# A decoder layer on eight cores: rounding moved to GpSimd, softmax biases to ScalarE, half-size weight loads, TensorE fillers and new instruction lists

## The chip, the cores and the metric

The kernel runs on one Trainium2 chip, on 8 cores, each with one batch element of its own; the cores don't talk to each other. The metric is device time in microseconds (us) of the slowest core. In the profile PE is TensorE's matmuls, PEld its weight loads, DVE is VectorE, ACT is ScalarE, POOL is GpSimd and SP is SyncE, whose queue issues the DMAs.

## The reference

Per core, on a 256x256 token block `x` (float32):

```python
x = x + attn(layernorm(x))     # returns its input plus the mean over 16 heads; K Q^T, triu, softmax; only the diagonal of attn is used on the values
x = x + einsum('bsd,sod->bso', layernorm(x), ctx[itok])     # one of 8 matrices per token
h = layernorm(x)               # then a feed-forward block in fake NVFP4
gate, up = nvfp4_linear(h, gate_w), nvfp4_linear(h, up_w)
x = x + nvfp4_linear(silu(gate) * up, down_w)
# nvfp4_linear: per 16 values a scale (amax / 6, rounded to e4m3), then quotients rounded to e2m1, for activations and weights
```

## The kernel before, in words

The 256 tokens are two halves of 128 (`h` or `half`, 0 and 1). Everything lies in SBUF for the whole run. Each engine has one list of calls, written by hand at the end of its block; an engine works through its list in order and waits on semaphores for the others, so the lists set the order of the work. There is no planner.

**Loading.** SP issues `x`, then four groups of key and query weights (`wkq`, 512 KB each) with `gate_w` and `up_w` (1 MB each) behind the first and the second group, then `down_w`, the value weights and the context matrices. DVE takes the block maxima of a whole weight matrix as it lands (`weight_amax`, line 859), TensorE spreads them over the partitions (`spread_maxima`, line 638), and DVE works out the block scales (`weight_scales`, lines 871 to 907) and the first quotients (`weight_quotients`, line 913).

**Weight quantisation.** It goes on through the attention in six chunks of 128x1024: quotients (DVE for chunks 0 to 3, POOL for 4 and 5, line 342), a squared term and a base added by ACT (`weight_magic`, lines 474 and 476), two rounding additions by POOL (`weight_round`, lines 353 and 356), a clip by DVE (`weight_clip`, line 916), the scale by POOL (`weight_scale`, line 365), a transposing DMA.

**Attention.** TensorE projects keys and queries (`project`, line 581), forms scores (line 611), takes the diagonal (line 620) and projects values. ACT copies scores out of PSUM (lines 439 and 450), DVE masks them and takes row minima (`softmax`, lines 849 and 852) and multiplies the minima into the bias of the exponential (line 855), ACT runs the exponentials with that bias (lines 444 and 455). The first attention half to finish is half 1. Then come the values scaled by the attention diagonal (`scale_values`, line 968), the output projection (`project_values`, line 671), and `add_attention` (line 973).

**Cross layer.** LayerNorm: DVE forms mean and variance (lines 830 to 832), POOL the reciprocal root (line 304), DVE the shift (line 840), ACT normalises (line 424). TensorE transposes (line 677) and multiplies with all eight context matrices, two at a time (`cross`, line 689, four steps per half), and DVE picks each token's matrix (`select_layers`, line 982).

**Feed-forward.** DVE scales and rounds the activations (`x_scales`, `quantise_x`), TensorE runs `gate_up` (line 714), ACT the silu (line 497), DVE the product (`hidden_product`, line 1010), the block maxima (line 1015), the scales, the quotients (`hidden_quotients`, line 913, in place in PSUM), and behind ACT's squared term (`hidden_magic`, line 485) two rounding operations and a clip (`hidden_round`, lines 928, 929, 916). The scale (`hidden_scale`) is on POOL for three of the four pieces (line 371) and on DVE for the last (line 1034). TensorE transposes (line 723) and runs `down` (line 735), DVE adds (line 1038).

Before its first real work TensorE runs nine 128x128 float32 matmuls of the identity with itself (line 742).

## Time and profile before

| | before |
|---|---|
| median of 3 runs | 125.29 us (123.53 to 125.61) |
| the profiled execution's own time | 123.51 us |
| its span on the slowest core (core 5) | 121.7 us |
| spans of the 8 cores | 118.7 to 121.7 us |
| busy share of PE, DVE, ACT, POOL | 74%, 75%, 46%, 52% |
| instructions of PE, DVE, ACT, POOL | 370, 206, 130, 87 |
| DMA | 11.62 MB, mean 95 GB/s |

The span runs from the first to the last instruction of a core; the 1.8 us between it and the execution's own time lie around it. A busy share is an average over stages with different limits, so the stages below are read from the timelines. A float32 matmul with a 128-column weight appears as two records.

### The profile page before, as it was taken

To read this page: it belongs to the slowest core of one execution; us is meant where nothing else is said; L and a number is where in the kernel's file an instruction comes from. 1 tells how busy PE (TensorE), PEld (TensorE's weight loads), DVE (VectorE), ACT (ScalarE), POOL (GpSimd) and SP (SyncE) were. 2 spreads that over 40 slices of the span, in tenths; PEclk is the share of its full clock that TensorE was granted. 3 is DMA by queue.
4 is the path that set the end of the run, shared out by engine and by line. 5 is a ranking of instruction groups with operands and counts; after the bars stand their busy time and mean duration, and the time that the engine had idled before them with its cause. 6 is when DMAs were issued, how large, how long until landed. Compare 5 with 4: busy or idle time off the path is not lost.

```text
span 121.7 us, 1289 instructions; the slowest of 8 cores (118.7 to 121.7 us)
## 1 busy us (share of the span) xinstructions
PE 89.8 (74%) x370; PEld 58.9 (48%) x370; DVE 91.5 (75%) x206; ACT 56.1 (46%) x130; POOL 63.1 (52%) x87
## 2 busy tenths in 40 slices
PE   3977856999999799969769989539998019002671
PEld 3955636788688588748333347314432003001430
DVE  0513557999999889899789777447496999999961
ACT  4013010367974999999297700075007423403330
POOL 6672220172899992019499299884926000603510
PEclk9999888578888888888866888885788755855566
DMA  3899999999800000000400400044001200040001
GB/s 80 211 285 323 315 323 345 350 323 331 293 16 3 0 3 5 0 0 0 86 1 0 86 0 0 0 86 86 0 0 38 48 3 5 0 86 0 0 23 63
DMA packets 8359, 11.62 MB, mean 95 GB/s; under 512 B 6560, under 2 KB 6816, under 8 KB 7456
## 3 DMA queue, kind: packets, MB, share of 16 engines
q1 hardware_dynamic: 8352, 11.54, 32.3%
q8 instruction: 3, 0.05, 0.1%
q14 instruction: 4, 0.03, 0.1%
HBM read 9.70 MB, written 0.26 MB: 82 GB/s over the span
## 4 chain that ended last, share of the span: by engine, by line
DVE 44%; PE 33%; DMA 11%; issue 4%; ACT 3%; POOL 1%; SPq 1%; DVEq 0%
PE bank L689 16%; DMA ffn_raw<-up_w 11%; PE bank L581 5%; DVE w_y L913 5%; DVE T L849 4%; DVE w_s L859 4%; PE bank L671 3%; DVE row_min L852 3%; DVE kq L929 2%; PE bank L611 2%; DVE bank L928 2%; DVE h_s L1015 2%; DVE bank L913 2%; DVE bank L1010 2%; ACT xn L424 2%
## 5 line engine op out<-in xcount | busy, mean ns | idle before, releaser
L689 PE MATMUL bank<-ctx_sb,xn2T 128*128 128x512 f32 x32 | 20.2, 795 | 0.9 <-ACT xn2T L489 0.9
L581 PE MATMUL bank<-xnT,wkq_raw 128*128 128x256 f32 x64 | 18.5, 453 | 1.7 <-DMA wkq_raw<-wkq 1.1
L365 POOL TENSOR_TENSOR ffn_raw<-ffn_raw,w_s 128x512 bf16<-128x512 bf16 x12 | 12.7, 1077 | 12.3 <-DVE ffn_raw L916 12.3
L581 PEld LDWEIGHTS bank<-xnT,wkq_raw 128*128 128x128 f32 x64 | 14.3, 228 | 5.0 <-DMA wkq_raw<-wkq 1.5
L353 POOL TENSOR_TENSOR w_y<-w_y,w_m 128x512 f32<-128x512 f32 x12 | 13.6, 1154 | 5.6 <-ACT w_m L476 5.6
L356 POOL TENSOR_TENSOR ffn_raw<-w_y,w_m 128x512 bf16<-128x512 f32 x12 | 14.6, 1235 | 0.0
L333 POOL TENSOR_TENSOR kq_prod<-kq 128x256 f32<-128x256 f32 x8 | 6.0, 746 | 14.7 <-ACT kq L506 14.7
L689 PEld LDWEIGHTS bank<-ctx_sb,xn2T 128*128 128x128 f32 x32 | 7.8, 253 | 10.9 <-issue 9.1
L859 DVE TENSOR_REDUCE w_s<-ffn_raw 128x128 f32<-128x2048 f32 x3 | 6.8, 2281 | 7.6 <-DMA ffn_raw<-gate_w 4.8
L506 ACT ACTIVATE kq<-bank 128x512 f32<-128x512 f32 x8 | 4.8, 596 | 16.3 <-PE bank L581 16.3
L982 DVE SCALAR_TENSOR_TENSOR res<-bank,layer_sel,res 128x256 f32<-128x256 f32 x16 | 7.7, 482 | 4.6 <-PE bank L689 4.3
L723 PE MATMUL bank<-ident_b,kq 128*128 128x128 bf16 x16 | 2.3, 290 | 10.1 <-POOL kq L371 9.4
L671 PE MATMUL bank<-wo_sb,vT 128*128 128x256 f32 x32 | 8.8, 439 | 0.6 <-DVE vT L968 0.6
L581 PE MATMUL bank<-xnT,wv_raw 128*128 128x256 f32 x32 | 9.2, 445 | 0.0
L849 DVE SCALAR_TENSOR_TENSOR T<-T,bank 128x512 f32<-128x512 f32 x12 | 7.8, 679 | 1.3 <-ACT T L450 0.8
L611 PE MATMUL bank<-kq 64*128 64x256 f32 (+1 forms) x64 | 8.1, 390 | 0.7 <-DVE T L849 0.7
L444 ACT ACTIVATE T<-T,row_bias 128x256 f32<-128x256 f32 x16 | 8.0, 505 | 0.7 <-DVE row_bias L855 0.7
L671 PEld LDWEIGHTS bank<-wo_sb,vT 128*128 128x128 f32 x32 | 7.0, 222 | 2.5 <-issue 1.1
L342 POOL TENSOR_TENSOR w_y<-ffn_raw,w_s 128x1024 f32<-128x1024 f32 x2 | 4.0, 1984 | 7.6 <-DVE w_s L879 7.6
L852 DVE TENSOR_REDUCE row_min<-T 128x2 f32<-128x512 f32 (+1 forms) x12 | 7.6, 674 | 0.0
L581 PEld LDWEIGHTS bank<-xnT,wv_raw 128*128 128x128 f32 x32 | 6.8, 222 | 1.0
L913 DVE SCALAR_TENSOR_TENSOR w_y<-ffn_raw,sc,w_s 128x1024 f32<-128x1024 f32 x4 | 7.2, 1815 | 0.0
(142 smaller groups left out, 176.8 us busy)
## 6 DMA issues: line engine op xcount, KB each, us to landing
wkq_raw<-wkq SPq DMA_DIRECT2D x4, 512.0 KB, 12.6
ctx_sb<-ctx_t SPq DMA_DIRECT2D x2, 1024.0 KB, 26.1
ffn_raw<-gate_w SPq DMA_DIRECT2D x1, 1024.0 KB, 9.5
ffn_raw<-up_w SPq DMA_DIRECT2D x1, 1024.0 KB, 14.0
ffn_raw<-down_w SPq DMA_DIRECT2D x1, 1024.0 KB, 17.4
wv_raw<-wv_down SPq DMA_DIRECT2D x1, 1024.0 KB, 19.3
wo_sb<-wv_up SPq DMA_DIRECT2D x1, 1024.0 KB, 21.8
x_all<-x SPq DMA_DIRECT2D x1, 258.0 KB, 3.0
```

What stands on the lines that cost most here:

```text
L353: nc.gpsimd.tensor_tensor(y[i], y[i], m[i], ALU.add).then_inc(w_sum, 1)
L356: last = nc.gpsimd.tensor_tensor(q[i], y[i], m[i], ALU.subtract)
L365: last = nc.gpsimd.tensor_tensor(blocks_of(q), blocks_of(q), spread(s8), ALU.mult)
L444: e = nc.scalar.activation(T0[:, u % 4, i], T0[:, u % 4, i], ACT.Exp, bias=row_bias[:, 0, h:h + 1], scale=-EXP_SCALE, accum_out=row_sum[:, ...
L581: m = nc.tensor.matmul(dst, w[:, c], xnT[:, c], start=(c == 0), stop=(c == EC - 1))
L611: nc.tensor.matmul(banks[j][:, i * n:(i + 1) * n], kq[rows, k, 0, S - n if half else 0:S if half else P], kq[rows, k, 1, S - n:S], start=( ...
L671: m = nc.tensor.matmul(delta_ps[h], vT[:, p, half_rows(h)], wo_sb[:, p], start=(p == 0), stop=(p == PAIRS - 1))
L689: m = nc.tensor.matmul(y_ps[h][q % 2], xn2T[:, h, c], ctx_sb[:, 2 * q:2 * q + 2, c], start=(c == 0), stop=(c == EC - 1))
L849: nc.vector.scalar_tensor_tensor(flat(t), flat(t), 0.0, sc_bank(half, u)[:], ALU.is_equal, ALU.subtract).then_inc(t_ready[half], 1)
L852: nc.vector.tensor_reduce(row_min[:, half, heads(u)], t, AX.X, ALU.min).then_inc(min_ready[half], 1)
L859: step(nc.vector.tensor_reduce(w_s[:, n, 0], blocks_of(ffn_raw[:, n]), AX.X, ALU.max, apply_absolute_value=True))
L913: return nc.vector.scalar_tensor_tensor(blocks_of(y), blocks_of(src), col(ratio), spread(inv), ALU.mult, ALU.mult)
```

## The change

- `gate_w`, `up_w` and `down_w` are each loaded by two DMAs of half the size, with a semaphore each, and `weight_amax` takes each half as it lands.
- The bias multiplication of the softmax goes from DVE to ACT (`row_biases`); six calls are placed in ACT's list.
- The LayerNorm shift of the second and third LayerNorm goes from DVE to POOL, right behind the reciprocal root.
- For half 1 of the gated products the quotients go to SBUF (`h_y`, in the space of `vT`) instead of back to PSUM; ACT adds the base by a second operation (`hidden_magic`); POOL does the two rounding additions (`hidden_round`), DVE only the clip (`hidden_clip`). Half 0 stays as it was.
- TensorE gets fillers, `keep_busy(n)`: n matmuls of the identity with itself into a part of a bank that nobody reads: 2 ahead of `project(0)`, 2 ahead of `transpose_xn2(1)`, 8 ahead of `transpose_xn2(0)`, 28 ahead of `transpose_x(0)` and 18 ahead of `transpose_hidden(1, 1)`.
- The lists of ACT, POOL, DVE and TensorE are reordered.

```diff
+        h_y = vT[:].rearrange("p k s -> p (k s)")[:, 0:I].rearrange("p (j i) -> p j i", j=2)
...
+        w_in = [[sem(f"{n}_in{f}") for f in range(2)] for n in ("gate", "up", "down")]
...
-            for g in range(GROUPS):
+            def group(g):
                 sp.dma_start(wkq_raw[:, g], wkq[g]).then_inc(wkq_in[g], 16)
-                if g < 2:
-
-                    sp.dma_start(ffn_raw[:, g].rearrange("p (c h) -> p c h", h=E), (gate_w, up_w)[g]).then_inc(w_in[g], 16)
-            sp.dma_start(ffn_raw[:, 2].rearrange("p (c i) -> p c i", i=I), down_w).then_inc(w_in[2], 16)
+
+            def ffn(n, f):
+                rows = slice(f * IC // 2, (f + 1) * IC // 2)
+                if n < 2:
+                    sp.dma_start(ffn_raw[:, n, chunk(n, f)].rearrange("p (c h) -> p c h", h=E), (gate_w, up_w)[n][:, rows]).then_inc(w_in[n][f], 16)
+                else:
+                    sp.dma_start(ffn_raw[:, n, chunk(n, f)], down_w[:, f]).then_inc(w_in[n][f], 16)
+
+            group(0)
+            ffn(0, 0)
+            ffn(0, 1)
+            group(1)
+            ffn(1, 0)
+            ffn(1, 1)
+            group(2)
+            group(3)
+            ffn(2, 0)
+            ffn(2, 1)
...
+                if i > 0:
+                    pool.wait_ge(ln_ready[i][h], 1)
+                    nc.gpsimd.tensor_scalar(ln_shift[:, i, h:h + 1], ln_mv[:, i, h, 0:1], ln_rstd[:, i, h:h + 1], -1.0, ALU.mult, ALU.mult).then_inc(ln_shifted[i][h], 1)
...
+            def hidden_round(j):
+
+                cols = slice(j * HALF_I, (j + 1) * HALF_I)
+                pool.wait_ge(h_m_ready, j + 1)
+                nc.gpsimd.tensor_tensor(h_y[:, j], h_y[:, j], h_m[:, 1, cols], ALU.add).then_inc(h_sum, 1)
+                pool.wait_ge(h_sum, j + 1)
+                nc.gpsimd.tensor_tensor(h_q[:, 1, cols], h_y[:, j], h_m[:, 1, cols], ALU.subtract).then_inc(h_rounded, 1)
...
             nc.gpsimd.tensor_copy(ident_b[:], ident[:]).then_inc(const_done, 1)
             rstd(0, 0)
             rstd(0, 1)
-            find_layers()
             product(0)
+            attention_residual()
             product(1)
             product(2)
             product(3)
-            attention_residual()
             product(4)
+            weight_round(0)
             product(5)
-            weight_round(0)
+            weight_round(1)
             product(6)
-            weight_round(1)
+            weight_round(2)
             product(7)
-            weight_round(2)
+            find_layers()
             weight_quotients(4)
+            weight_round(3)
+            rstd(1, 1)
+            weight_quotients(5)
             weight_scale(0)
-            rstd(1, 1)
-            weight_round(3)
             weight_scale(1)
             weight_round(4)
-            weight_quotients(5)
+            weight_scale(2)
             rstd(2, 1)
-            weight_scale(2)
             rstd(1, 0)
             weight_scale(3)
             weight_round(5)
             weight_scale(4)
             rstd(2, 0)
             weight_scale(5)
+            hidden_round(0)
             hidden_scale(1, 0)
+            hidden_round(1)
             hidden_scale(1, 1)
             hidden_scale(0, 0)
...
 
+            def row_biases(half, m):
+
+                act.wait_ge(min_ready[half], 2 * m + 2)
+                n = H // (4, 2)[half]
+                nc.scalar.mul(row_bias[:, half, n * m:n * m + n], row_min[:, half, n * m:n * m + n], EXP_SCALE).then_inc(bias_ready[half], 1)
+
             def exp0(u):
                 act.wait_ge(bias_ready[0], u // 2 + 1)
...
                 cols = slice(j * HALF_I, (j + 1) * HALF_I)
-                nc.scalar.activation(h_m[:, h, cols], up_ps[h][j][:], ACT.Square, scale=ROOT).then_inc(h_m_full[h], 1)
+                nc.scalar.activation(h_m[:, h, cols], h_y[:, j] if h else up_ps[h][j][:], ACT.Square, scale=ROOT).then_inc(h_m_full[h], 1)
+                if h == 1:
+                    act.wait_ge(h_m_full[h], j + 1)
+                    nc.scalar.activation(h_m[:, h, cols], h_m[:, h, cols], ACT.Identity, bias=base_col[:]).then_inc(h_m_ready, 1)
 
             def copy_xn2T(h):
...
             project(2)
+            copy_head_rows()
             project(3)
-            copy_head_rows()
             copy_scores0(0)
             project(4)
+            weight_magic(0)
             copy_scores0(1)
             project(5)
-            weight_magic(0)
+            row_biases(0, 0)
             weight_magic(1)
-            project(6)
             copy_scores1(0)
             copy_scores1(1)
+            copy_scores0(2)
+            project(6)
             exp0(0)
...
-            exp0(1)
             copy_attnT(1)
+            weight_magic(3)
             copy_scores0(4)
             copy_scores0(5)
-            exp0(2)
+            row_biases(0, 2)
             exp0(3)
-            weight_magic(3)
             copy_scores0(6)
             normalise(1, 1, xn2[:, 1])
             copy_scores0(7)
             copy_xn2T(1)
             exp0(4)
+            row_biases(0, 3)
             exp0(5)
             exp0(6)
+            diagonal_exp(0)
             exp0(7)
-            diagonal_exp(0)
             weight_magic(4)
             copy_attnT(0)
             normalise(1, 0, xn2[:, 0])
...
             x_magic(1)
             copy_xqT(1)
             silu(1, 0)
+            silu(1, 1)
             normalise(2, 0, xn3[:, 0])
-            silu(1, 1)
             x_magic(0)
+            hidden_magic(1, 0)
             copy_xqT(0)
             silu(0, 0)
-            hidden_magic(1, 0)
+            hidden_magic(1, 1)
             silu(0, 1)
-            hidden_magic(1, 1)
             hidden_magic(0, 0)
+            hidden_magic(0, 1)
             copy_hqT(1, 0)
-            hidden_magic(0, 1)
             copy_hqT(1, 1)
             copy_hqT(0, 0)
             copy_hqT(0, 1)
...
+            def keep_busy(n, late=False):
+
+                if late:
+                    pe.wait_ge(silu_ready[1], 2)
+                ps = bank[6][:, 2 * P:3 * P] if late else bank[7][:, 3 * P:4 * P]
+                for i in range(n):
+                    nc.tensor.matmul(ps, ident[:], ident[:], start=True, stop=True)
...
+            keep_busy(2)
             transpose_xn2(1)
...
+            keep_busy(8)
             transpose_xn2(0)
...
             gate_up(1, 1)
+            keep_busy(28)
             transpose_x(0)
...
             transpose_hidden(1, 0)
+            keep_busy(18, True)
             transpose_hidden(1, 1)
...
-            def shift(i, h):
-                dve.wait_ge(ln_ready[i][h], 1)
-                nc.vector.tensor_scalar(ln_shift[:, i, h:h + 1], ln_mv[:, i, h, 0:1], ln_rstd[:, i, h:h + 1], -1.0, ALU.mult, ALU.mult).then_inc(ln_shifted[i][h], 1)
...
-                dve.wait_ge(min_ready[half], 2 * m + 2)
-                n = H // (4, 2)[half]
-                nc.vector.tensor_scalar(row_bias[:, half, n * m:n * m + n], row_min[:, half, n * m:n * m + n], EXP_SCALE, None, ALU.mult).then_inc(bias_ready[half], 1)
-
-            def weight_amax(n):
-                dve.wait_ge(w_in[n], 16)
-                step(nc.vector.tensor_reduce(w_s[:, n, 0], blocks_of(ffn_raw[:, n]), AX.X, ALU.max, apply_absolute_value=True))
-                nc.vector.tensor_reduce(wmax[:, 0, n:n + 1], w_s[:, n, 0], AX.X, ALU.max).then_inc(amax_done, 1)
+
+            def weight_amax(n, f):
+                dve.wait_ge(w_in[n][f], 16)
+                nb = slice(f * NB_W // 2, (f + 1) * NB_W // 2)
+                last = nc.vector.tensor_reduce(w_s[:, n, 0, nb], blocks_of(ffn_raw[:, n, chunk(n, f)]), AX.X, ALU.max, apply_absolute_value=True)
+                if f == 1:
+                    step(last)
+                    nc.vector.tensor_reduce(wmax[:, 0, n:n + 1], w_s[:, n, 0], AX.X, ALU.max).then_inc(amax_done, 1)
...
-                quotients(up_ps[h][j][:], up_ps[h][j][:], R_H, h_s[:, INV, h, half_blocks(j)]).then_inc(h_y_ready[h], 1)
+                if h == 1:
+
+                    dve.wait_ge(delta_full[0], 1)
+                quotients(h_y[:, j] if h else up_ps[h][j][:], up_ps[h][j][:], R_H, h_s[:, INV, h, half_blocks(j)]).then_inc(h_y_ready[h], 1)
...
+            def hidden_clip(j):
+                dve.wait_ge(h_rounded, j + 1)
+                clip(h_q[:, 1, j * HALF_I:(j + 1) * HALF_I]).then_inc(h_clipped[1], 1)
...
-            weight_amax(0)
-            weight_amax(1)
+            weight_amax(0, 0)
+            weight_amax(0, 1)
+            weight_amax(1, 0)
+            weight_amax(1, 1)
             weight_max(0, 2)
             weight_scales(0, 2)
             weight_quotients(0)
             weight_quotients(1)
             softmax(0, 0)
-            weight_amax(2)
+            weight_amax(2, 0)
+            weight_amax(2, 1)
+            weight_quotients(2)
             softmax(1, 0)
-            weight_quotients(2)
+            input_scales()
...
             softmax(0, 3)
             shift_diagonal(0)
-            weight_clip(2)
             select_layers(1, 0)
             attention_weights(0)
+            weight_clip(2)
             select_layers(1, 1)
             select_layers(1, 2)
...
             x_scales(1)
-            output_scales()
             select_layers(0, 0)
             select_layers(0, 1)
             quantise_x(1)
             weight_clip(4)
+            weight_clip(5)
             select_layers(0, 2)
             select_layers(0, 3)
-            shift(2, 0)
             hidden_product(1, 0)
+            hidden_product(1, 1)
+            hidden_max(1)
             x_scales(0)
-            hidden_product(1, 1)
-            quantise_x(0)
-            hidden_max(1)
             hidden_scales(1)
             hidden_quotients(1, 0)
+            quantise_x(0)
+            hidden_quotients(1, 1)
+            hidden_clip(0)
             hidden_product(0, 0)
-            weight_clip(5)
-            hidden_quotients(1, 1)
             hidden_product(0, 1)
             hidden_max(0)
             hidden_scales(0)
-            hidden_round(1, 0)
             hidden_quotients(0, 0)
-            hidden_round(1, 1)
+            hidden_clip(1)
             hidden_quotients(0, 1)
             hidden_round(0, 0)
             hidden_round(0, 1)
...
```

## Rows read from the trace of the kernel before

**Rows 1.** The chain that ended last, shares of the span by engine (page, part 4).

```profile
DVE 44%; PE 33%; DMA 11%; issue 4%; ACT 3%; POOL 1%; SPq 1%; DVEq 0%
```

**Rows 2.** Timeline of DVE, 16 to 31 us: start, duration, engine, line, operation.

```profile
16.58 2.29 DVE L859 TENSOR_REDUCE w_s<-ffn_raw 128x128 f32<-128x2048 f32 x1 [2.80 <-DMA ffn_raw<-up_w]
...
30.93 1.03 DVE L855 TENSOR_SCALAR row_bias<-row_min 128x4 f32<-128x4 f32 x1
```

**Rows 3.** Timeline of PE, 40 to 91 us, same columns; last idle time and releaser.

```profile
40.53 1.36 PE L611 MATMUL bank<-kq 64*128 64x128 f32 x16 [0.72 <-DVE T L849]
...
62.38 7.82 PE L689 MATMUL bank<-ctx_sb,xn2T 128*128 128x512 f32 x12 [0.46 <-ACT xn2T L489]
...
71.14 2.34 PE L689 MATMUL bank<-ctx_sb,xn2T 128*128 128x512 f32 x4
...
73.31 4.37 PE L671 MATMUL bank<-wo_sb,vT 128*128 128x256 f32 x16
...
81.53 10.01 PE L689 MATMUL bank<-ctx_sb,xn2T 128*128 128x512 f32 x16 [0.46 <-ACT xn2T L489]
```

**Rows 4.** Two-microsecond windows of core 5: busy time by engine, granted clock, DMA.

```profile
64.00:66.00 2.00, 2.00 (x4) 0.85 (x3) 1.97 (x4) 1.28 (x6) 2.00 (x3) 0.56 0.00 0
...
84.00:86.00 2.00, 2.00 (x3) 0.67 (x2) 1.18 (x4) 0.00 (x0) 2.00 (x3) 0.50 0.07 14
```

**Rows 5.** Timeline of DVE, 91 to 117 us.

```profile
91.67 1.00 DVE L982 SCALAR_TENSOR_TENSOR res<-bank,layer_sel,res 128x256 f32<-128x256 f32 x2 [0.31 <-PE bank L689]
...
95.08 0.42 DVE L994 TENSOR_REDUCE x_s<-xn 128x16 f32<-128x256 f32 x1
...
97.21 0.69 DVE L1010 TENSOR_TENSOR bank<-T,bank 128x512 f32<-128x512 f32 x1
...
97.81 0.42 DVE L928 SCALAR_TENSOR_TENSOR x_all<-x_m,x_all 128x256 f32<-128x256 bf16 x1
...
99.32 1.28 DVE L1015 TENSOR_REDUCE h_s<-bank 128x32 f32<-128x512 f32 x2
...
100.64 0.25 DVE L901 TENSOR_SCALAR h_s<-h_s,sc 128x64 f32<-128x64 f32 x1
...
102.40 0.76 DVE L913 SCALAR_TENSOR_TENSOR bank<-bank,sc,h_s 128x512 f32<-128x512 f32 x1
...
108.45 0.70 DVE L928 SCALAR_TENSOR_TENSOR bank<-kq,bank 128x512 f32<-128x512 bf16 x1
...
116.51 0.69 DVE L1034 TENSOR_TENSOR kq<-kq,h_s 128x512 bf16<-128x512 bf16 x1
```

**Rows 6.** DMA issues: KB each, median us from issue to landing (page, part 6).

```profile
ffn_raw<-up_w SPq DMA_DIRECT2D x1, 1024.0 KB, 14.0
```

**Rows 7.** ACT by line and shape: count, busy us, mean ns, idle before.

```profile
L474 ACT ACTIVATE w_m<-w_y 128x1024 bf16<-128x1024 f32 x6 | 6.3, 1051 | 1.6 <-DVE w_y L913 1.6
...
L465 ACT ACTIVATE dg_t<-dg_t 128x16 f32<-128x16 f32 x2 | 0.4, 210 | 0.0
```

**Rows 8.** Line 855 on DVE: durations min/median/max in ns.

```profile
L855 DVE TENSOR_SCALAR row_bias<-row_min x6: 232/930/1189, 30.9 to 63.8; 128x4 f32<-128x4 f32 x4, 128x8 f32<-128x8 f32 x2
```

**Rows 9.** POOL by line and shape.

```profile
L353 POOL TENSOR_TENSOR w_y<-w_y,w_m 128x512 f32<-128x512 f32 x12 | 13.6, 1154 | 5.6 <-ACT w_m L476 5.6
...
L320 POOL TENSOR_SCALAR idx_f<-idx_f 128x2 f32<-128x2 f32 x1 | 0.2, 230 | 0.1
```

**Rows 10.** Timeline of PE: identity matmuls at the start and midway, projections behind them.

```profile
1.87 4.21 PE L742 MATMUL bank<-ident 128*128 128x128 f32 x18 [1.87 <-POOL ident L299]
...
7.82 3.72 PE L581 MATMUL bank<-xnT,wkq_raw 128*128 128x256 f32 x16 [0.68 <-ACT xnT L428]
...
44.99 0.44 PE L638 MATMUL bank<-ident,wmax 128*128 128x128 f32 x2
...
45.26 1.12 PE L620 MATMUL bank<-pair_sel,kq_prod 128*128 128x2 f32 x8
```

**Rows 11.** Line 913 on DVE, the 128x1024 weight quotients: min/median/max in ns.

```profile
L913 DVE SCALAR_TENSOR_TENSOR w_y<-ffn_raw,sc,w_s x4: 1277/1866/2251, 24.9 to 51.8; 128x1024 f32<-128x1024 f32 x4
```

50 lines of the change are left out of this document (26 added, 24 removed).

## The prediction, made before the change was built

> **What bounds the kernel now.** I read the chain of waits first: VectorE holds 44% of it and TensorE 33%, ScalarE and GpSimd 3% and 1% [rows 1]. So DVE is the bound in some stages, TensorE in others, and what an edit is worth depends on its stage. I then followed both timelines. Four stages come out. (a) Until 16.58 DVE waits for `up_w`, then reduces all of it in 2.29 us [rows 2], and works almost without a gap through scales, quotients and softmax. (b) From 40.53 TensorE is the bound: it had waited 0.72 us for a masked score tile [rows 3] and then has work without a gap until the attention is transposed. (c) From 62.38 to 91.5 the cross layer: TensorE again, except for the LayerNorm hand-overs. (d) From 92.67, where the last selection ends, DVE works down its list to 117.20 (116.51 + 0.69) [rows 5]; transpose, `down`, an addition and the store follow in 4.5 us of the 121.7 span.
>
> The windows show what TensorE's clock does in (c): granted 0.56 at 64 to 66 and 0.50 at 84 to 86 [rows 4], the lower of its two levels (1.2 GHz); both stretches follow an idle time at a LayerNorm. A step of four records in between takes 2.17 us (71.14 to 73.31) [rows 3].
>
> **The change part by part**, as differences on the path that sets the end.
>
> *Half loads.* Once `up_w` has landed only half a matrix is left to reduce: 2.29 / 2 = 1.15 us earlier. The three extra issues on SP's queue stand ahead of transfers that take 14.0 us from issue to landing [rows 6]; that queue hides them, and at worst they cost the 1.15 back. But ACT's list now has `weight_magic(0)`, two operations of about 1.05 [rows 7], ahead of `copy_scores0(1)`, for which the second mask operation of `softmax(0, 0)` waits. 2.1 us of queue stand against 1.15 of gain: the ends are -1.15 and +0.95, and I take 0, because ACT had waiting time there that absorbs part of it.
>
> *Softmax bias.* Six operations leave DVE, 0.23 to 1.19 us each [rows 8]. The first two, 1.03 [rows 2] and about 0.23, lie between `softmax(0, 0)` and `softmax(0, 1)`, so the tile for which TensorE waits comes some 1.2 earlier. TensorE can only use the 0.72 that it waited [rows 3], since its own queue ahead of that is unchanged: **-0.7**. The other four lie beside TensorE's gapless stretch and are hidden, but the last stands ahead of `select_layers(1, 0)` (next step). On ACT a bias costs about 0.21, as the 128x16 operation there [rows 7]; behind each wait exponentials and score copies that need it or follow DVE anyway: 0 on the path, 1.3 if all six count.
>
> *Cross layer, half 1.* Two fillers stand in the idle time ahead of it. Three steps at 2.17 are 6.5; now they took 7.82, less 0.17 that such a row overlaps the next (2.34 against 2.17) [rows 3]: **-1.15**. This needs the clock to stay up and DVE to have freed the first bank in time; with the bias (up to 1.19) and `weight_clip(2)` moved from in front of the selection it has. Ends: 0 and -1.3.
>
> *LayerNorm shift on POOL.* DVE's small operation goes, a similar one on POOL comes (0.23 for 128x2 [rows 9]) with a wait on its own root: +0.03 in each of three hand-overs, **+0.1**. Queued behind it on POOL are only weight chunks. The new order on POOL is the larger matter: `weight_round(3)`, four operations of 1.15 [rows 9], now stands ahead of `rstd(1, 1)`. By my count it ends as the variance arrives: 0 taken, 0.9 at worst. On ACT `copy_attnT(0)` now follows `weight_magic(4)` (2.1): **+0.2**, between 0 and 2.1.
>
> *Cross layer, half 0.* Four steps at 2.17 are 8.7; they took 10.01 - 0.17: **-1.15**, if eight fillers keep the clock up. A filler's price is bounded by two rows [rows 10]: 0.27 (one identity matmul at 44.99, its successor at 45.26) and 0.47 (nine in 4.21 at the start). I take 0.27, because the fillers follow busy stretches as that one does. Eight are 2.2 to 3.7; the gap from 77.68 (73.31 + 4.37) to 81.53 [rows 3] is 3.85, with a transpose and a copy of less than 1 us at its end. They fit at 0.27.
>
> *The tail.* DVE loses two roundings of two operations (4 x 0.70 [rows 5] = 2.8), the last weight clip, moved forward (about 0.4), and a shift (about 0.2): 3.4. Two waits come in. `hidden_clip(0)` waits for ACT's two operations (about 1.2) and POOL's two additions (2 x 1.15 [rows 9]), 3.5 after the quotients; `quantise_x(0)` (97.81 to 99.32) and the next quotients (0.76) [rows 5] cover 2.2, so 1.3 is idle. And `silu(0, 1)` now stands behind `hidden_magic(1, 1)` on ACT: 1.2 more, as `x_scales(0)`, behind the product, the maxima and so on, makes half 0 late. Net 3.4 - 2.5: **-0.8**, ends 0 and -2. What GpSimd does for the second piece is hidden under maxima and scales (99.32 to 102.40, 3.1 us [rows 5]). The 28 fillers: `gate_up(1, 1)` ends about 2 us after the selection, `quantise_x(0)` by DVE's list about 10.3 after it; 8.3 us of room, 7.6 at 0.27. The 18 have 5.8 between two pieces of half 1 and need 4.9. If the cover goes, see the last rival.
>
> **Sum:** 0 - 0.7 - 1.15 + 0.1 + 0.2 - 1.15 - 0.8 = -3.5. From the profiled execution's 123.51 that is 120.0; that execution lies at the low end of the runs shown, 1.8 under their median. From the median, 125.29, it is **121.8 us**, with an own range of 120.0 to 123.6.
>
> **A rule weighed.** The quotients of one shape took 1.28, 1.87 and 2.25 us [rows 11], and line 855, on a few columns, between 0.23 and 1.19 [rows 8]; the long ones lie beside GpSimd work. The Trainium skill ("SBUF — State Buffer", section "SBUF: two separate sides") says that VectorE and GpSimd share a port pair, an exclusive lock: whichever starts first holds it for its whole instruction and the other blocks. The trace agrees with it. By that rule the waits don't leave with line 855; the next DVE operation that needs the pair inherits them, and rounding on GpSimd makes new ones.
>
> **The rivals.**
>
> *The fillers don't keep the clock up* (they do not do what they are for, or the rest of the idle time is enough to lower it): both cross layers keep their time, -3.5 + 2.3 = -1.2, **124.1**. For it: the fillers ahead of half 1 are half a microsecond in an idle of over one. Against: the fillers ahead of half 0 nearly close the gap. Chance 0.20.
>
> *DVE's waits come back elsewhere.* POOL's order is denser; `quantise_x(1)`, four operations, now meets `weight_round(5)`, and the small operations of the attention weights and scales meet POOL too. A collision costs up to about 1 us (2.25 - 1.28 [rows 11]; 1.19 - 0.23 [rows 8]); three on the path are +3: **124.8**. Against: where TensorE is the bound such waits are hidden. Chance 0.16.
>
> *Slower: the fillers overrun their room.* TensorE works in order, and the transposes stand behind the fillers. It decides at 8.3 / 28 = 0.30 us a filler. At 0.47 the 8 run over by 0.9, the 28 by 4.8, the 18 by so much that about 1 shows at the end, and no clock is won: -3.5 + 2.3 + 6.7 = +5.5, **130.8**. For it: the row of nine. Against: right behind those nine, records of 256 columns took 0.23 each (3.72 / 16), as long as the nine's with 128 (4.21 / 18) [rows 10]; so the nine ran at the lower level and left the engine at the upper one. Chance 0.09.
>
> **How the numbers follow.** Forecast 0.50, rivals 0.20, 0.16 and 0.09; 0.05 for more gain than forecast (the 1.15 of the loads kept: 120.6 and less). The range starts from the forecast with that 1.15 and the tail's better end, seen from the lowest run shown: 118.8. It ends above both middle rivals with an unhidden wait of 1.2: 126.0. Left out are the slower rival and the extremes. A measurement here tells about 2% from no change, 2.5 us: faster is below 122.8, slower above 127.8. Of the forecast 0.42 lies below 122.8, with the 0.05 and a little of the rivals 0.50; slower is the last rival and a bad case of the second, 0.11; the rest, 0.39, is no change.
>
> **What would show it.** Half loads: the last reduction of `up_w` near 1.15; `softmax(0, 0)` with a gap before its second mask operation. Bias: no idle time of TensorE ahead of the scores at about 39.8. Clock: windows of both cross layers without 0.50, steps near 2.17. Tail: DVE idle before the first `hidden_clip` and before the second product of half 0. Fillers: pitch 0.27, and the transposes behind them released by DVE, not by TensorE's own queue. I am wrong if a cross step still takes 2.5 on the slowest core, if `rstd(1, 1)` finds POOL in `weight_round(3)`, or if the 28 fillers end after `quantise_x(0)`.

## The result: slower, 126.45 us

The changed kernel took 126.45 us (median of 4 runs, 125.50 to 128.09), the kernel before 125.03 in the same comparison. Ratios, here and below, leave out executions in which one die's cores ran longer at a lower clock, so they aren't the quotients of these medians: 1.0219, 95% interval 1.0161 to 1.0277. That is slower, clear of noise. The forecast was 121.8, the range 118.8 to 126.0. The profiled execution took 126.14, its span on core 5 124.0.

The table cuts both profiled executions at the same marks, as after minus before in us, on core 5 (the slowest of both) and as the mean of the eight cores. "Transposed" is the start of the transposition of an attention half.

| from, to | forecast | core 5 | mean |
|---|---|---|---|
| start, attention 1 transposed | -0.7 | -0.57 | -0.04 |
| there, `project_values(1)` starts | 0 | **+2.16** | **+2.20** |
| there, `cross(1)` starts | 0 | **+2.32** | **+1.69** |
| there, attention 0 transposed | -1.15 | -1.08 | -1.20 |
| there, `cross(0)` starts | +0.3 | +0.13 | -0.23 |
| there, last selection ends | -1.15 | +0.07 | -0.14 |
| there, last addition ends | -0.8 | -0.76 | -0.93 |
| sum | -3.5 | +2.27 | +1.35 |

Two stages that I had costed at nothing lost 4.5 us on core 5 and 3.9 on the mean. This is what the change does there to VectorE's list; the diff of the change above leaves this part out:

```diff
             attention_weights(1)
+            scale_down_reciprocals()
             weight_quotients(3)
+            weight_clip(1)
             scale_values(1, 0)
-            scale_down_reciprocals()
-            weight_clip(0)
             scale_values(1, 1)
             softmax(0, 2)
-            weight_clip(1)
             add_attention(1)
```

The timelines show what came of it. Before, on core 5 (VectorE, GpSimd, TensorE; columns as in [rows 2]):

```profile
53.24 0.69 DVE L968 TENSOR_TENSOR vT<-vT,bank 128x512 f32<-128x512 f32 x1 [0.16 <-PE bank L658]
54.04 0.42 DVE L916 TENSOR_SCALAR ffn_raw<-ffn_raw 128x1024 bf16<-128x1024 bf16 x1
...
54.20 2.04 POOL L342 TENSOR_TENSOR w_y<-ffn_raw,w_s 128x1024 f32<-128x1024 f32 x1 [7.64 <-DVE w_s L879]
...
54.07 4.46 PE L671 MATMUL bank<-wo_sb,vT 128*128 128x256 f32 x16 [0.61 <-DVE vT L968]
```

After, the same three engines:

```profile
51.57 1.28 DVE L966 SCALAR_TENSOR_TENSOR w_y<-ffn_raw,sc,w_s 128x1024 f32<-128x1024 f32 x1
52.77 2.15 DVE L969 TENSOR_SCALAR ffn_raw<-ffn_raw 128x1024 bf16<-128x1024 bf16 x1
54.84 1.27 DVE L1021 TENSOR_TENSOR vT<-vT,bank 128x512 f32<-128x512 f32 x2
...
51.74 2.90 POOL L361 TENSOR_TENSOR w_y<-ffn_raw,w_s 128x1024 f32<-128x1024 f32 x1 [2.50 <-DVE w_s L932]
...
52.20 0.70 PE L702 MATMUL bank<-attnT,head_rows 96*128 96x128 bf16 x8 [0.37 <-ACT attnT L504]
55.66 6.66 PE L715 MATMUL bank<-wo_sb,vT 128*128 128x256 f32 x16 [2.75 <-DVE vT L1021]
```

The clip (line 969) took 2.15 us where it took 0.42, on all eight cores alike. It stands ahead of `scale_values(1, 0)` now (line 1021), for which TensorE waits: 2.75 us idle instead of 0.61. GpSimd's divide (`weight_quotients(4)`), which `scale_down_reciprocals` releases, was under way beside it, from 51.74 to 54.64; the clip ended at 54.92, 0.28 behind it, and by 0.28 on the other cores too. Before, the divide began after the clip had started, and behind the scaling that mattered. Then project_values itself took 6.66 instead of 4.46. The windows say why (columns as in [rows 4]):

```profile
52.00:54.00 2.00, 0.70 (x8) 0.51 (x8) 2.00 (x2) 1.21 (x2) 2.00 (x1) 0.81 0.00 0
54.00:56.00 2.00, 0.34 (x1) 0.37 (x2) 2.00 (x3) 1.97 (x3) 1.38 (x2) 0.58 0.00 0
56.00:58.00 2.00, 2.00 (x6) 1.55 (x6) 2.00 (x5) 0.14 (x1) 2.00 (x3) 0.50 0.00 0
58.00:60.00 2.00, 2.00 (x6) 1.61 (x5) 0.50 (x1) 1.20 (x5) 1.76 (x2) 0.50 0.00 0
```

Behind the idle time TensorE's granted clock was 0.50, the lower of its two levels, for most of the projection (0.50 from 56 to 61, 0.81 again from 62). So one 0.42 us operation in a bad place cost 2.2 us of waiting and 2.2 of pace.

The rest of TensorE's timeline after, to be read against [rows 3, 10]:

```profile
66.29 6.75 PE L733 MATMUL bank<-ctx_sb,xn2T 128*128 128x512 f32 x12 [0.46 <-ACT xn2T L527]
...
80.35 2.31 PE L789 MATMUL bank<-ident 128*128 128x128 f32 x16
83.54 0.49 PE L721 MATMUL bank<-ident,xn 128*128 128x128 f32 x2 [0.87 <-ACT xn L453]
84.49 10.00 PE L733 MATMUL bank<-ctx_sb,xn2T 128*128 128x512 f32 x16 [0.46 <-ACT xn2T L527]
...
97.19 7.64 PE L789 MATMUL bank<-ident 128*128 128x128 f32 x56
105.93 0.31 PE L743 MATMUL bank<-ident_b,x_q 128*128 128x128 bf16 x2 [1.10 <-DVE x_q L1057]
...
110.03 5.04 PE L789 MATMUL bank<-ident 128*128 128x128 f32 x36
```

The first cross layer gained (7.82 before). The second kept its 10 us: behind eight fillers TensorE still idled 0.87 and 0.46. The 28 fillers took 7.64, 0.27 each, and the transposes behind them waited 1.10 for VectorE: they overran nothing. On cores 2, 3, 6 and 7, granted 1.00 rather than 0.81, a filler took 0.23, the 28 ended 2.9 to 3.3 us early, and `gate_up(0)` ran as slowly as before there (0.84 us a record pair, against 0.53 on the other four).

### The profile page after: what moved, and what is told of

It is laid out like the page before. It is cut to its first block, busy times and chain, and to the rows that moved or that the text cites. A ratio compares the mean times of both kernels' runs of the same rounds, so it can differ in the third digit from the quotient of the medians.

```text
span 124.0 us, 1531 instructions; the slowest of 8 cores (118.6 to 124.0 us)
## 1 busy us (share of the span) xinstructions
PE 103.6 (84%) x486; PEld 75.0 (60%) x486; DVE 85.0 (69%) x195; ACT 57.9 (47%) x138; POOL 69.8 (56%) x95
## 4 chain that ended last, share of the span: by engine, by line
PE 34%; DVE 25%; ACT 21%; DMA 11%; issue 3%; SPq 3%; POOL 1%; POOLq 0%
PE bank L733 15%; DMA ffn_raw<-up_w 11%; PE bank L715 9%; PE bank L625 4%; ACT T L490 4%; ACT w_m L511 3%; ACT w_m L509 2%; ACT T L535 2%; DVE row_min L905 2%; DVE ffn_raw L969 2%; DVE h_s L1068 2%; DVE T L902 2%; ACT T L479 1%; SPq L274 1%; ACT T L468 1%
## 5 line engine op out<-in xcount | busy, mean ns | idle before, releaser
L733 PE MATMUL bank<-ctx_sb,xn2T 128*128 128x512 f32 x32 | 19.1, 756 | 0.9 <-ACT xn2T L527 0.9
L625 PE MATMUL bank<-xnT,wkq_raw 128*128 128x256 f32 x64 | 17.8, 441 | 0.8 <-DMA wkq_raw<-wkq 0.8
L372 POOL TENSOR_TENSOR w_y<-w_y,w_m 128x512 f32<-128x512 f32 x12 | 14.6, 1235 | 6.3 <-ACT w_m L511 6.3
L789 PE MATMUL bank<-ident 128*128 128x128 f32 x116 | 16.4, 308 | 0.7 <-ACT xnT L457 0.7
L789 PEld LDWEIGHTS bank<-ident 128*128 128x128 f32 x116 | 16.0, 222 | 1.2 <-ACT xnT L457 0.9
L375 POOL TENSOR_TENSOR ffn_raw<-w_y,w_m 128x512 bf16<-128x512 f32 x12 | 13.8, 1169 | 0.0
L715 PE MATMUL bank<-wo_sb,vT 128*128 128x256 f32 x32 | 11.0, 521 | 2.8 <-DVE vT L1021 2.8
L910 DVE TENSOR_REDUCE w_s<-ffn_raw 128x64 f32<-128x1024 f32 x6 | 7.2, 1216 | 6.8 <-DMA ffn_raw<-gate_w 4.0
L715 PEld LDWEIGHTS bank<-wo_sb,vT 128*128 128x128 f32 x32 | 8.6, 271 | 5.3 <-issue 3.2
L320 POOL TENSOR_TENSOR ln_rstd<-ln_var,minus_half 128x1 f32<-128x1 f32 x6 | 3.3, 553 | 7.4 <-DVE ln_var L889 6.1
```

Source lines behind the costliest of these rows:

```text
L372: nc.gpsimd.tensor_tensor(y[i], y[i], m[i], ALU.add).then_inc(w_sum, 1)
L375: last = nc.gpsimd.tensor_tensor(q[i], y[i], m[i], ALU.subtract)
L625: m = nc.tensor.matmul(dst, w[:, c], xnT[:, c], start=(c == 0), stop=(c == EC - 1))
L715: m = nc.tensor.matmul(delta_ps[h], vT[:, p, half_rows(h)], wo_sb[:, p], start=(p == 0), stop=(p == PAIRS - 1))
L733: m = nc.tensor.matmul(y_ps[h][q % 2], xn2T[:, h, c], ctx_sb[:, 2 * q:2 * q + 2, c], start=(c == 0), stop=(c == EC - 1))
L789: nc.tensor.matmul(ps, ident[:], ident[:], start=True, stop=True)
```

## The experiments

Times are medians; the ratios are to the kernel before in the same comparison, since its own median moved between 123.8 and 124.6 from one to the next.

**e1 and e2: the collision taken away by order.** On VectorE, e1 puts the clip behind the scalings; e2 keeps it and lets the operation that releases GpSimd's divide follow the first scaling.

```diff
e1:         weight_quotients(3)
-           weight_clip(1)
            scale_values(1, 0)
            scale_values(1, 1)
+           weight_clip(1)
e2:
-           scale_down_reciprocals()
            weight_quotients(3)
            weight_clip(1)
            scale_values(1, 0)
+           scale_down_reciprocals()
            scale_values(1, 1)
```

> The changed kernel with one call moved: DVE's weight_clip(1) behind scale_values(1, 1) instead of ahead of scale_values(1, 0). Theory 1 (the clip, blocked by GpSimd's weight_quotients(4), holds back the value scaling, TensorE idles 2.75 us ahead of project_values(1) and its clock then falls): project_values(1) starts about 2 us earlier and takes 4.5 instead of 6.7 us, the kernel takes 122 to 123 us. Rival A (the loss lies in the clock of the cross layers and in the new tail, the clip only takes up slack): 125.5 to 127, as the changed kernel.

> The changed kernel with scale_down_reciprocals moved behind scale_values(1, 0), so that GpSimd's weight_quotients(4), which waits for it, can't start before the clip. The clip stays where the change put it. Theory 1 with the port pair as its cause: the clip takes 0.4 us again although its place is the same, project_values(1) starts 1.5 to 2 us earlier, 122 to 123.5 us. Rival B (the place of the clip costs, whatever GpSimd does, or the clip is long for another reason): the clip stays at 1 to 2 us, 125 to 127 us.

Measured: e1 123.57 (0.9898, 0.9854 to 0.9941), e2 123.75 (0.9933, 0.9885 to 0.9982). Slowest core of e2, the same rows:

```profile
51.73 0.42 DVE L969 TENSOR_SCALAR ffn_raw<-ffn_raw 128x1024 bf16<-128x1024 bf16 x1
...
53.03 1.93 POOL L361 TENSOR_TENSOR w_y<-ffn_raw,w_s 128x1024 f32<-128x1024 f32 x1 [4.60 <-DVE w_s L932]
...
52.89 4.46 PE L715 MATMUL bank<-wo_sb,vT 128*128 128x256 f32 x16 [0.77 <-DVE vT L1021]
```

The clip is back at 0.42, the divide at 1.93, the projection at 4.46. On seven of the eight cores of e2 that is so. In e1 the clip is still held (0.87 to 0.97 us, ending 0.28 behind the divide on every core), but nothing waits behind it. Either order turns the loss into a gain of about 1 us, a little less than expected. The two medians lie 2.7 to 2.9 us below the changed kernel's, less than the 4.5 of the two stages. In the changed kernel, where the clock fell in project_values(1), `cross(1)` ran faster (6.5 us on the mean, against 7.2 in e2), which gave part back.

**e3: no fillers.** All but the nine at the start are left out.

> The changed kernel without any keep_busy call. Theory 1: the fillers are no part of the loss; without them the cross layer of half 1 starts with a lower clock and gate_up(0) runs at about 0.85 a pair instead of 0.53, 126.5 to 129 us. Rival C (the fillers overrun or load the die, and are the loss): 123 to 125 us.

Measured: 127.24 (1.0179, 1.0075 to 1.0283). Nothing of the loss was the fillers'. `gate_up(0)` paces at 0.83 to 0.85 us a record pair on all cores, instead of 0.52 on four; `cross(1)` takes 6.75 without them too.

**e4: the idle time filled.** Nine fillers between `spread_attention(1)` and `project_values(1)`; the clip keeps its place.

```diff
            spread_attention(1)
+           keep_busy(9)
            project_values(1)
```

> The changed kernel with nine more fillers between spread_attention(1) and project_values(1), where TensorE idles 2.75 us. The clip stays in the way. Theory 1 (the loss has two parts, a wait of about 1.7 and a clock fall of about 2.2): project_values(1) starts as late as in the changed kernel, 55.7, but takes 4.5 instead of 6.7; 124 to 125 us. Rival D (the fall of the clock comes from elsewhere, or fillers don't hold it): 126 to 127 us.

Measured: 124.00 (0.9933, 0.9885 to 0.9980). TensorE on the slowest core:

```profile
54.08 2.65 PE L789 MATMUL bank<-ident 128*128 128x128 f32 x18
56.96 4.46 PE L715 MATMUL bank<-wo_sb,vT 128*128 128x256 f32 x16 [0.24 <-DVE vT L1022]
```

The projection starts as late as in the changed kernel, 4.1 us behind the transposition on the mean in both, and runs at its old pace, on all eight cores. That separates the pace (1.9 us of the stage on the mean, about 2.4 of 126.45) from the waiting.

**e5: the collision put into the kernel before.** The only edit to that kernel:

```diff
+           scale_down_reciprocals()
            weight_quotients(3)
+           weight_clip(0)
            scale_values(1, 0)
-           scale_down_reciprocals()
-           weight_clip(0)
            scale_values(1, 1)
```

> The kernel before with one thing from the change: on VectorE scale_down_reciprocals, weight_quotients(3) and weight_clip(0) stand ahead of scale_values(1,0), so that GpSimd's weight_quotients(4) is free to run beside the clip. My theory (the clip is held back while GpSimd's two-operand divide runs, the vT scaling is late by that, and TensorE's granted clock falls in the gap): the clip takes about 2 us where it took 0.42, project_values(1) starts 1.5 to 2 us later and takes over 6 us where it took 4.5, and the time rises by 3 to 4 us, to 127 to 129 from about 124.5. The rival (the loss belongs to other parts of the change, and such a clip beside GpSimd costs nothing that lasts): at most 125.5.

Measured: 127.63 (1.0245, 1.0142 to 1.0347). Slowest core, VectorE and GpSimd:

```profile
53.40 2.15 DVE L916 TENSOR_SCALAR ffn_raw<-ffn_raw 128x1024 bf16<-128x1024 bf16 x1
...
52.37 2.91 POOL L342 TENSOR_TENSOR w_y<-ffn_raw,w_s 128x1024 f32<-128x1024 f32 x1 [5.60 <-DVE w_s L879]
...
56.30 6.76 PE L671 MATMUL bank<-wo_sb,vT 128*128 128x256 f32 x16 [2.63 <-DVE vT L968]
```

The clip takes 2.15 on all eight cores, ending 0.28 behind the divide again. TensorE idles 2.63 and the projection takes 6.76. This order alone costs the old kernel 3.1 us; none of the change's other parts is needed.

**e6: the early lists.** e2, and two moves undone: `scores(0, 0)` ahead of `spread_maxima(0)` on TensorE, `copy_scores0(1)` ahead of `weight_magic(0)` on ScalarE.

> The changed kernel with scale_down_reciprocals behind scale_values(1,0) (as in the run that had it late, 123.75), and with two moves of the lists undone: on TensorE scores(0,0) stands ahead of spread_maxima(0) again, and on ScalarE copy_scores0(1) ahead of weight_magic(0). My theory (these two moves ate the gain of the softmax bias on ScalarE): project(3) starts about 1.5 us earlier, the transpose of the second half's attention 1 to 1.5 us earlier, and the time is 1 to 1.5 us below that run, about 122.5. The rival (the early stage is bound elsewhere, by the landing of the weights or by ScalarE): no change, 123.7.

Measured: 122.47 (0.9899, 0.9797 to 1.0000). From the maximum of `up_w` to the transposed attention 1, mean of the cores: 32.4 us before, 32.2 after, 33.0 in e2, 31.3 here. One run alone says little, as e5, whose lists are the old ones up to there, has 33.0; but all ten runs with the two moves undone have 31.3 to 32.0, and the six that keep them 32.2 to 33.1. So those moves had eaten about 1 us. That it is the gain of the softmax bias is argued: no run gives the bias back to VectorE. The times of e2 and e6 alone don't tell the two apart.

**e7 and e12: whole loads.** e2 and e6 with one DMA per feed-forward matrix again.

> The changed kernel with scale_down_reciprocals behind scale_values(1,0), and with each feed-forward matrix loaded whole again, in one transfer, instead of in two halves. If half loads are worth nothing here (my step of the sum): the same time as with halves within 0.5 us, 123.3 to 124.2. If the reduction of up_w's first half, which halves let begin earlier, was worth anything, 0.5 to 1 us more; if the second halves land later than whole matrices did and that was on the path, 0.5 to 1.2 us less.

> The version with early lists (122.47), with each feed-forward matrix loaded whole. With the late reciprocals alone, whole loads measured 123.3 against 123.75, not resolved. If half loads cost something (the second half lands later than a whole matrix did): 121.7 to 122.2. If they are worth something once TensorE's list no longer waits (the first half's reduction runs earlier): 123.0 or more. If nothing: 122.5 within 0.3.

Measured: e7 123.30 (0.9943, 0.9894 to 0.9993), e12 121.95 (0.9837, 0.9790 to 0.9883). Half loads are worth nothing that shows; a small loss isn't excluded.

**e8: a reordered tail.** e6, `weight_clip(1)` next to `weight_clip(0)`, and new lists behind the last selection (in the expectation), with 19 and 22 fillers.

> The changed kernel with all that the traces point to: scale_down_reciprocals behind scale_values(1,0), weight_clip(1) next to weight_clip(0), scores(0,0) and copy_scores0(1) back in their old places, and the tail's lists reordered: on VectorE x_scales(0) and quantise_x(0) ahead of the second half's hidden maximum and scales, both hidden clips behind the first half's quotients, on GpSimd both roundings ahead of the scales, on ScalarE silu(0,1) ahead of the second half's hidden magic, and fewer and earlier fillers on TensorE (19 and 22). My theory (what binds the tail is VectorE's and ScalarE's order, with idle time of TensorE ahead of the first half's products): 2 to 3.5 us below the version with the late reciprocals, 120 to 121.7. The rival (the tail is a chain through the down product that these orders don't shorten): as that version with the early lists alone, 122.5 to 123.7.

Measured: 124.23 (0.9999, 0.9963 to 1.0035): a miss. The tail, from the last selection to the last addition, took 28.3 us (mean) against 26.1 in e6. Core 2, VectorE's scales of half 0 and GpSimd's roundings:

```profile
105.22 1.20 DVE L956 TENSOR_SCALAR h_s<-h_s 128x64 bf16<-128x64 f32 x1
106.46 1.11 DVE L957 TENSOR_TENSOR h_s<-h_s 128x64 f32<-128x64 f32 x1
107.60 1.20 DVE L958 SCALAR_TENSOR_TENSOR h_s<-h_s 128x64 f32<-128x64 f32 x1
...
105.22 1.16 POOL L393 TENSOR_TENSOR kq<-vT,kq 128x512 bf16<-128x512 f32 x1
106.33 1.16 POOL L391 TENSOR_TENSOR vT<-vT,kq 128x512 f32<-128x512 f32 x1
107.57 1.15 POOL L393 TENSOR_TENSOR kq<-vT,kq 128x512 bf16<-128x512 f32 x1
```

Three operations of 0.2 us took 1.1 to 1.2 on all eight cores, each ending as a GpSimd rounding ended (0.05 to 0.08 behind it). That is 2.9 us more on VectorE, whose list behind the last selection took 25.5 against 23.6; no run takes this apart from e8's other moves. In the changed kernel, by luck of its order, the same three fall between the roundings and take 0.19 to 0.23.

**e9, e10 and e15: the fillers.** e6 with 12 instead of 8 ahead of `cross(0)`; e6 without any; and, later, e14 with 7 instead of 2 ahead of `cross(1)`.

> The version with early lists (late reciprocals, scores(0,0) and copy_scores0(1) in their old places, 122.47), with 12 fillers instead of 8 ahead of the first half's cross layer. In that version TensorE still idles 0.88 us behind the eight and another 0.46 behind the transposes on the cores whose clock falls. If these rests of idle time are what lowers the clock: cross(0) falls from 10.0 to 8.7 us on those cores, the idle time behind the fillers goes, and the time is 1 to 1.3 us lower, 121.2 to 121.5. The rival (the 0.46 alone is enough, or what counts lies earlier): cross(0) stays at 10.0 on the slowest cores and the time at 122.5, or 0.2 above it where the fillers overrun.

> The version with early lists (122.47), without any filler. What the fillers are worth where nothing else is late: my sum gave them 1.15 for each cross layer. The traces so far say that cross(1) runs at full pace without them and cross(0) falls with them, so that only gate_up(0) gains (about 0.5 us a pair, some 0.7 at the end, as the changed kernel lost without its fillers): 123.0 to 123.4. If my sum was right after all: 124.8.

Measured: e9 121.04 (0.9730, 0.9658 to 0.9803), a little better than forecast; e10 123.56 (1.0012, 0.9953 to 1.0071), a little above its range. Core 5 of e6, then core 6 of e6, then core 5 of e9:

```profile
75.82 2.31 PE L789 MATMUL bank<-ident 128*128 128x128 f32 x16
79.01 0.49 PE L721 MATMUL bank<-ident,xn 128*128 128x128 f32 x2 [0.88 <-ACT xn L453]
79.96 10.00 PE L733 MATMUL bank<-ctx_sb,xn2T 128*128 128x512 f32 x16 [0.46 <-ACT xn2T L527]
```

```profile
79.73 0.49 PE L721 MATMUL bank<-ident,xn 128*128 128x128 f32 x2 [0.88 <-ACT xn L453]
80.68 8.69 PE L733 MATMUL bank<-ctx_sb,xn2T 128*128 128x512 f32 x16 [0.46 <-ACT xn2T L527]
```

```profile
76.48 3.37 PE L789 MATMUL bank<-ident 128*128 128x128 f32 x24
79.68 0.48 PE L721 MATMUL bank<-ident,xn 128*128 128x128 f32 x2
80.62 8.69 PE L733 MATMUL bank<-ctx_sb,xn2T 128*128 128x512 f32 x16 [0.46 <-ACT xn2T L527]
```

With the 0.88 closed, `cross(0)` takes 8.69 or 7.13 on all eight cores. The 0.46 alone doesn't lower the clock here. Nor does the 0.88 always: core 6 of e6 kept its clock behind the same idle times, and e7 did so on all eight cores. Over the ten runs with eight fillers the clock fell in `cross(0)` on 33 of 80 cores, with twelve (e9, e14 to e16) on none of 32, with no filler (before, e3, e5, e10) on all 32. So eight make it a matter of luck, and twelve hold it.

Not all of the 1.31 us arrives. On cores at 8.69 the last selection ends 10.74 us behind the start of `cross(0)`, on those at 10.00 it ends 11.20 behind it: 0.46 us. The first operation of `quantise_x(1)`, which stands ahead of the last selections, now comes earlier and meets GpSimd's `weight_round(5)`. VectorE on core 5 of e6, then VectorE and GpSimd on core 5 of e9:

```profile
86.93 0.42 DVE L981 SCALAR_TENSOR_TENSOR x_all<-x_m,x_all 128x256 f32<-128x256 bf16 x1
```

```profile
86.28 1.27 DVE L981 SCALAR_TENSOR_TENSOR x_all<-x_m,x_all 128x256 f32<-128x256 bf16 x1
...
85.00 2.27 POOL L375 TENSOR_TENSOR ffn_raw<-w_y,w_m 128x512 bf16<-128x512 f32 x2
```

It is held for the missing 0.85 us and ends 0.28 behind GpSimd, on every core with 8.69 of e6, e9 and e14. The tail is shorter on these cores, so that by the last addition 0.9 to 1.05 us are won in e9, near the 1.15 of my sum.

> The version with early lists, whole loads and 12 fillers ahead of cross(0) (120.36), with 7 fillers instead of 2 ahead of the second half's LayerNorm transposes. There TensorE still idles 1.46 us (1.19 to 2.56 by core) behind the two fillers. If that idle time is what lowers the clock in cross(1), as it was for cross(0): the stretch from the first cross matmul to the transposed attention is 6.6 us on all cores (6.2 at the full clock) instead of 7.4 on the mean, and the time 0.7 to 1.1 lower, 119.3 to 119.7. The rival (VectorE, which frees the banks, sets that stretch, or the 0.46 behind the transposes is enough): 7.4 stays, and 120.4.

Measured: e15 120.79 (0.9692, 0.9620 to 0.9765), against 0.9720 of e14: the same. `cross(1)` does fall to 6.4 us on the mean, from 7.4, but on six cores `project_values(1)` runs partly at 0.50, so the addition behind it comes 0.9 later. The seven fillers can't have done that, as they stand behind `project_values(1)` in TensorE's list. All eight cores of this profile were granted 1.00 at that point; in e14 six were granted 0.81. In the twelve other runs without the collision or e4's fillers, the clock fell there on 21 of 26 cores granted 1.00 and on 3 of 70 granted 0.81. So the two profiles can't be set against each other, and what five more fillers are worth stays open, as does the reason for the falls.

**e11 and e13: the rounding back on VectorE.** e6 with the old tail lists of VectorE, ScalarE and GpSimd; e13 without the 18 late fillers as well.

> The version with early lists (122.47), with the rounding of the second half's gated products (the first that are made) back on VectorE and the tail's lists of VectorE and ScalarE as in the kernel before; the fillers stay. My step of the sum: GpSimd's rounding is worth 0.8 us of the tail, so 123.3, and the stretch from the last selection to the last addition grows from 26.1 to about 26.9 on the mean of the cores. The rival (the fillers or the shift on GpSimd gave the 0.8, and the rounding nothing): 122.5.

> The version with the rounding back on VectorE (126.76), without the 18 late fillers. In that run VectorE's list behind the last selection took 25.1 us against 23.6 with GpSimd's rounding, and from its end to the last addition 5.1 us passed against 2.6; in the 2.5 us between, TensorE worked off the 18 fillers (7.19 us, 0.40 each, behind 8.1 us of idle time). My theory: 2.5 of the 4.3 are the fillers' and 1.5 the rounding's: 124.0 to 124.4. The rival (all of it is the rounding, the fillers only filled a wait): 126 or more.

Measured: e11 126.76 (1.0277, 1.0204 to 1.0350), e13 123.23 (0.9938, 0.9897 to 0.9979). TensorE on core 2 of e11:

```profile
108.21 0.61 PE L754 MATMUL bank<-ident_b,kq 128*128 128x128 bf16 x4 [9.03 <-POOL kq L390]
108.61 6.16 PE L776 MATMUL bank<-ident 128*128 128x128 f32 x36
114.61 0.39 PE L754 MATMUL bank<-ident_b,kq 128*128 128x128 bf16 x4
```

Both missed their ranges, e11 by 3.5 us above, e13 by 0.8 below. Behind 7 to 9 us of idle time a filler costs 0.33 to 0.40 (6.16 / 18 on core 2), and on all eight cores the next transposes follow the 18 without a gap, in the queue's own time: the fillers outlast the wait that they were to bridge. Without them (e13) the tail is 2.4 us shorter on the mean and the time 3.5, so most of e11's loss is overrunning fillers. The rounding itself leaves 1.5 us more on VectorE's list (25.1 against 23.6 behind the last selection). In time e13 lies about 0.4% above e6, from which it differs by the 18 fillers too. That isn't resolved from zero, and the 0.8 forecast is neither shown nor excluded.

**e14: the failed steps mended together.** e6 with whole loads and 12 fillers ahead of `cross(0)`.

> The version with early lists, whole loads and 12 fillers ahead of cross(0). The 12 fillers took 1.4 from 122.47 and whole loads 0.5 (not resolved there); if they add, 120.5; if whole loads only meant noise, 121.0; if an earlier front meets another order of GpSimd and gives part back, 121.5 or more.

Measured: **120.36** (0.9720, 0.9668 to 0.9772), faster than both kernels. Its interval and that of e12, from which it differs by the four fillers alone, don't touch. It is level with e9, so whole loads add nothing that can be told.

**e16: GpSimd's old order around the LayerNorm.** e14 with:

```diff
            weight_quotients(4)
-           weight_round(3)
+           weight_scale(0)
            rstd(1, 1)
+           weight_round(3)
            weight_quotients(5)
-           weight_scale(0)
            weight_scale(1)
```

> The version with early lists, whole loads and 12 fillers ahead of cross(0) (120.36), with GpSimd's list around the second half's LayerNorm as in the kernel before: weight_scale(0), rstd(1,1), weight_round(3). If the 0.7 us that rstd(1,1) waits there is on the path: TensorE's idle time ahead of the LayerNorm transposes falls from 1.46 to about 0.8, cross(1) starts 0.7 earlier, and the time is 0.5 to 0.9 lower, 119.5 to 119.9; with the clock held in cross(1) as well, 119. The rival (the later weight_round(3) delays VectorE's clips or meets them at the memory, or the earlier start is lost at the next stage): 120.4 or more.

Measured: 127.35 (1.0288, 1.0197 to 1.0380): a miss, by 7 us. `rstd(1, 1)` does start with its variance, but everything behind it on GpSimd comes later and stands against VectorE's attention weights of half 0. Core 1:

```profile
67.28 0.86 DVE L1006 TENSOR_TENSOR dg_t<-dg_t 128x16 f32<-128x16 f32 x1
68.18 0.98 DVE L1009 CAST attn<-dg_t 128x16 bf16<-128x16 f32 x1
69.20 1.08 DVE L1010 TENSOR_TENSOR dg_t<-dg_t,attn 128x16 f32<-128x16 f32 x1
...
67.06 2.07 POOL L380 TENSOR_TENSOR ffn_raw<-ffn_raw,w_s 128x512 bf16<-128x512 bf16 x2
69.10 2.26 POOL L368 TENSOR_TENSOR w_y<-w_y,w_m 128x512 f32<-128x512 f32 x2
...
72.56 0.34 PE L686 MATMUL bank<-ident_b,attn 128*96 128x128 bf16 x1 [4.48 <-DVE attn L1012]
```

Five operations of 0.17 (three are shown) take 0.86 to 1.08, each ending 0.03 behind a GpSimd operation; TensorE waits 4.48 us for the last, and its granted clock falls from 1.00 to 0.50.

## Why the prediction was wrong, step by step

**The step that failed most: an edit never costed.** My list of VectorE's moves named `weight_clip(2)`, the last clip and the shift, but not that `weight_clip(1)` and `scale_down_reciprocals` now stand ahead of `scale_values(1, 0)`, on the path to project_values. Neither looked like anything: 0.42 and 0.28 us. So the sum has no term for the two stages behind the transposition of attention 1, and they took 4.5 of the 5.8 us between forecast and measurement on core 5. What I missed is that the second releases GpSimd's divide and the first is then held behind it. That is the mechanism of my second rival, and of the rule weighed there (the Trainium skill, "SBUF — State Buffer", "SBUF: two separate sides"); here the trace agrees with it, the held clip ending 0.28 us behind the divide. But the rival didn't name this place. What I held against it, that such waits are hidden where TensorE is the bound, failed here: TensorE stood 2.75 us. And its price, 1 us a collision, left out what a late operand does next: TensorE idles and its clock falls. One collision cost 4.5 us on core 5, and 2.7 to 3.1 of the time. e1, e2 and e5 show the cause from both sides, e4 its two halves. A place that the rival did name, `quantise_x(1)` against `weight_round(5)`, shows wherever `cross(0)` runs fast (e9).

**Softmax bias, -0.7:** on the mean it gained nothing. I had weighed `weight_magic(0)` against the half loads, but not `scores(0, 0)` moved behind `spread_maxima`. With both moves undone about 1 us came (e6 and nine other runs), the size priced; that it is the bias's isn't shown.

**Half loads, 0:** right. The second half of `up_w` lands later than the whole did (17.46 against 16.58 [rows 2]), which takes back most of what the shorter reduction gives; on the mean of the cores the last reduction ends at 17.9 instead of 17.7.

**Cross layer, half 1, -1.15:** -1.08, the right size for the wrong reason. It came without fillers too (e3): the clock's low stretch had fallen into project_values(1) and was over, as on seven of the changed kernel's eight cores no 0.50 stands in the layer. Where project_values runs at full pace again the layer takes 7.1 to 7.4 on the mean (e6, e9, e14).

**Shift and GpSimd's order, +0.1 and 0:** right in the changed kernel, where the late projection left GpSimd idle. In e6 `rstd(1, 1)` starts 0.7 behind its variance on six cores, near the 0.9 of my worse end. Undoing it was far worse (e16).

**Cross layer, half 0, -1.15:** +0.07 on core 5, which is 1.2 of the 5.8. A step still took 2.5 there, one of my signs of being wrong. This is the first rival's mechanism, for its second reason: the rest of the idle time can be enough. I counted that eight fillers fit, not how much they leave. They held the clock on cores 2, 3 and 6 and not on the other five; twelve fit and hold it everywhere (e9).

**Tail, -0.8:** -0.76. The waits came where they were put (VectorE idle 1.75 before the first `hidden_clip` and 0.83 before the second product, 2.6 against 2.5), and the price of a filler, 0.27, held on core 5. Two slips of mine change nothing: 3.4 - 2.5 is 0.9, and the range's lower end, worked out as I say it was, is 117.7.

**The slower rival** named the wrong mechanism for this change: nothing overran. It is real all the same; e11 shows it behind a long idle time, with a filler at 0.33 to 0.40, between the two bounds of its price.

## What to carry to other kernels

Where VectorE and GpSimd work beside each other, an order is priced by what runs beside an operation, not by its own duration: list what each moved operation releases on the other engine, and who waits behind the operation that is then held. A short wait ahead of a TensorE stage can be paid twice, once as idle time and once as pace. When filling idle time, count what is left over, look at every core and more than one run, and price a filler by what TensorE did just before it.

## What the hardware showed unexpectedly

- A held VectorE operation ends 0.03 to 0.3 us behind GpSimd's, whatever its size: 0.42 became 2.15, 0.2 became 1.2, and 0.17 became 0.86 to 1.08. All of these read and write SBUF alone. Others kept their time beside GpSimd: those with an operand in a PSUM bank (`scale_values` in e1, 0.68 each, inside the divide) and the reductions to row minima (0.63 in e16).
- It goes both ways: GpSimd's divide took 2.90 where it started beside VectorE's quotients, and 1.93 in e2, where it started behind them.
- Idle times of 2.4 to 2.9 us ahead of `project_values(1)` were followed by a granted clock of 0.50 on 24 of 24 cores (after, e3, e5), and on none of eight with nine fillers in them (e4). Ahead of `cross(0)`, with eight fillers, 0.9 to 1.4 and 0.46 us of idle time were followed by it on 33 of 80 cores, so idle time alone doesn't decide, and one core of one run doesn't tell. Why some cores are granted 0.81 and others 1.00 as the upper value stays open here.
